# Later counts for the waits that hold GpSimd's gathers behind the transposes in a deformable convolution

## Chip, core and metric

The kernel runs on one core of one Trainium2 chip. The metric is the device time of one execution in microseconds (us). Engines are named as the profile names them: PE is TensorE (PEld its weight loads), DVE is VectorE, ACT is ScalarE, POOL is GpSimd, SP is SyncE.

## What is computed

The input x has the shape (16, 64, 64, 64): 16 images of 64 channels and 64 x 64 pixels, in float32. Two residual blocks follow each other. The first is group norm, a 1x1 convolution to 128 channels, a depthwise 3x3 convolution whose kernel is computed for each image, mish, and a 1x1 convolution back. The second is the one around the change, a modulated deformable convolution:

```python
x = x + _L0_conv_ref(_gn(x), ...)
x = x + _L1_conv_ref(_gn(x), ...)
...
offset = _conv2d(x, w_off, b_off)
mask = jax.nn.sigmoid(_conv2d(x, w_mask, b_mask))
xd = _deform_conv(x, offset, mask, w_def)
cat = jnp.concatenate([xd, offset, mask], axis=1)
z = jnp.einsum('bihw,oi->bohw', cat, w_1x1[:, :, 0, 0]) + b_1x1[None, :, None, None]
...
return jax.nn.silu(z)
```

Inside `_deform_conv` each of the nine taps of a pixel is read at a fractional place: four neighbouring pixels (corners) are gathered, weighted, added and multiplied by the mask.

## The kernel before

The second block of an image b (0 to 15) is cut into eight chunks g (0 to 7) of 512 pixels; q = 8b + g numbers them from 0 to 127. A chunk has nine taps k (0 to 8). A table in HBM, `patch_table`, holds for each pixel the patch that one gather fetches.

For each chunk and tap the work passes through four engines:

- **POOL** (line 381) issues four gathers of 128 pixels each, 4608 in all, in the order of the chunks and taps, into the buffer `gat` of that tap. `gat` has ten buffers: one for each of the taps 0 to 7, and two that tap 8 uses in turn.
- **DVE** (`sample`, line 1084) waits for the gather of tap k, multiplies it by its weights (line 1096), and then adds the four corners of tap k-1 (`add_corners`, line 1081). So the corners of a tap are added after the multiply of the next tap. Between the taps, DVE does work for other images: `group` runs through a plan, a list of pairs (units, step), and does `step` once that many taps of the chunk are sampled.
- **PE** (`transposes`, line 541, matmul at line 545) transposes the taps in pairs, when DVE has added the corners of both: pair p holds taps 2p and 2p+1, and tap 8 alone is the fifth. Each of the five raises the semaphore `tap_mm` by one. It starts at GROUPS = 5, so after transposes p of chunk q it stands at 5q + 5 + p + 1.
- **ACT** copies the result out of PSUM, and PE multiplies it by the weights.

The plans around the change are those of DVE. In the chunks 1 to 3 of an image (`PLAN_BLOCK0`) the following stands among the nine taps: the product and residual of the first block for the next image, its depthwise convolution in three parts after taps 2, 3 and 5, and statistics. Chunk 0 has most of that, chunk 4 (`PLAN_NORM`) the group norm, and chunks 5 to 7 (`PLAN_PREPARE`) little beside the sampling coordinates (`points`) at the last. The images 14 and 15 have less of it or nothing, since no image, or only one, is left to prepare. SP loads x for a later image (1 MB twice) at the start of chunk 0.

POOL's order is fixed by its own instructions: image, chunk, tap. Ahead of some taps it waits for `tap_mm`; `THROTTLE` says ahead of which taps and for which count above 5q. As counts 1 to 5 above 5q are the five transposes of chunk q-1, and counts 6 and 7 those of pairs 0 and 1 of chunk q itself, `THROTTLE` is the distance that POOL keeps from DVE.

Of the kernel before, what the change touches and what calls it, by code (L numbers as in the profile page):

```python
# [41 lines left out]
GROUPS = PAIRS + 1  # L42
# [47 lines left out]
MEAN, VAR, POOL, UNITS, KERN = 400, 401, 402, 403, 404  # L90
MATH_STEPS = 17
IDX_STEP = 11
THROTTLE = {0: 1, 2: 2, 4: 3, 6: 4, 7: 5}
REC_SLOT = 16 * NCH // 2
LAST = (TR * PW - PIX) // 2
FIRST_ROWS = 16
# [6 lines left out]
def build(nc, ins, out):  # L103
# [5 lines left out]
    with ExitStack() as ctx:  # L109
# [252 lines left out]
        def _(pool):  # L362
# [4 lines left out]
            def image(b):  # L367
# [4 lines left out]
                for two in range(0, NCH // 2):  # L372
                    for i in range(2):
                        q = b * NCH + two * 2 + i
                        pool.wait_ge(ixu_done, q + 1)
                        for k in range(KK):
                            if k in THROTTLE:
                                pool.wait_ge(tap_mm, q * GROUPS + THROTTLE[k])
                            slot = k + i if k == KK - 1 else k
# [884 lines left out]
```

## Time and profile before

| | us |
|---|---|
| median of 3 runs | 5932.31 |
| lowest and highest | 5929.5 and 5934.33 |
| the profiled execution | 5934.56 |
| its span, first to last instruction | 5932.7 |

| engine | busy us | share of the span |
|---|---|---|
| DVE | 5011.4 | 84% |
| POOL | 4384.7 | 74% |
| PE | 2878.0 | 49% |
| ACT | 1687.2 | 28% |

The time is that of the core. Busy time leaves out register, branch and semaphore instructions and the issue of DMAs; an engine whose share is below all of the span can still be the one that sets the end, if the rest of its time goes to the steps between its instructions.

### The profile page before, as it was taken

Reading aid. Unit: us, or ns where it says so; the run is one execution under the profiler, and the core shown is the slowest. Engines: PE = TensorE matmul, PEld = TensorE weight load, DVE = VectorE, ACT = ScalarE, POOL = GpSimd, SP = SyncE. Lnnn points to the kernel's source line nnn. Section 1 sums busy time; section 2 is a strip of 40 time slices with the busy share of each in tenths; the row PEclk is TensorE's granted clock in tenths of the full one; section 3 lists DMA queues with packets and bytes.
Section 4 is the critical chain, followed back from the end, with each engine's and each line's share of the span. In section 5 each row is a group of like instructions: output and inputs, shape, how many; then the busy total and the mean of one; then the engine's idle time right before and its main releaser. Section 6 shows DMA issues by size and latency. Waiting matters only on the chain.

```text
span 5932.7 us, 27541 instructions
## 1 busy us (share of the span) xinstructions
PE 2878.0 (49%) x7284; PEld 1064.4 (18%) x7284; DVE 5011.4 (84%) x4373; ACT 1687.2 (28%) x2375; POOL 4384.7 (74%) x4614
## 2 busy tenths in 40 slices
PE   8463463634536355373643636345363543635323
PEld 3121121211112121121211212112121211211101
DVE  4988979789797887979889797897979879797666
ACT  3332322323223232232323323222232322323100
POOL 1777777777777777777777777777777777777776
PEclk8776575756757566675765757567575676757655
DMA  3344343443434434344343434434344343433333
GB/s 88 101 120 125 109 137 107 123 121 115 130 108 122 121 118 126 108 122 122 119 124 109 128 116 123 122 112 133 106 123 122 115 129 108 122 115 118 113 108 100
DMA packets 306947, 695.25 MB, mean 117 GB/s; under 512 B 79172, under 2 KB 148580, under 8 KB 304548
## 3 DMA queue, kind: packets, MB, share of 16 engines
q0 software_dynamic: 221184, 604.27, 33.7%
q1 hardware_dynamic: 85606, 89.22, 6.2%
q8 instruction: 57, 0.93, 0.1%
q14 instruction: 100, 0.82, 0.0%
HBM read 639.06 MB, written 54.12 MB: 117 GB/s over the span
## 4 chain that ended last, share of the span: by engine, by line
POOL 65%; issue 22%; DVE 9%; PE 2%; DMA 1%; ACT 0%; POOLq 0%; DVEq 0%; SPq 0%
POOL gat L381 65%; DVE pairs L1081 3%; DVE gat L1096 2%; DVE conv_ps L971 2%; DMA gat<-patch_table,ixu 1%; DVE stat L997 0%; DVE xb L995 0%; DVE single L1081 0%; PE tap_ps L545 0%; PE conv_ps L519 0%; PE conv_ps L451 0%; DVE conv_ps L968 0%; DVE stat L908 0%; DVE uc L974 0%; DVE np L1019 0%
## 5 line engine op out<-in xcount | busy, mean ns | idle before, releaser
L381 POOL DMA_INDIRECT gat<-patch_table,ixu x4608 | 4377.1, 950 | 1533.0 <-issue 1397.6
L1096 DVE TENSOR_TENSOR gat<-gat,wgt_ps 128x1024 f32<-128x1024 f32 x1152 | 1399.2, 1216 | 698.0 <-DMA gat<-patch_table,ixu 686.4
L1081 DVE TENSOR_REDUCE pairs<-gat 128x256 f32<-128x1024 f32 x1024 | 1937.2, 1892 | 0.0
L545 PE MATMUL tap_ps<-ident,pairs 128*128 128x128 f32 x2048 | 515.7, 400 | 2811.3 <-DVE pairs L1081 2810.9
L801 ACT ACTIVATE val<-tap_ps 128x512 f32<-128x512 f32 x512 | 305.4, 597 | 2608.7 <-PE tap_ps L545 2607.8
L545 PEld LDWEIGHTS tap_ps<-ident,pairs 128*128 128x128 f32 x2048 | 331.8, 199 | 3249.7 <-DVE pairs L1081 3237.3
L553 PE MATMUL z_ps<-val,w_pair 128*64 128x512 f32 x1024 | 883.8, 961 | 3.4 <-ACT val L801 3.4
L971 DVE SCALAR_TENSOR_TENSOR conv_ps<-xh,kb,conv_ps 128x1024 f32<-128x1024 f32 x480 | 617.8, 1287 | 12.7
L519 PE MATMUL yo_ps<-np,w_om 128*41 128x512 f32 x804 | 362.8, 601 | 6.2 <-DVE xb L995 4.8
L519 PE MATMUL conv_ps<-np,w_om 128*41 128x512 f32 x732 | 344.6, 622 | 0.0
L1081 DVE TENSOR_REDUCE single<-gat 128x256 f32<-128x1024 f32 x128 | 244.3, 1909 | 0.0
L553 PEld LDWEIGHTS z_ps<-val,w_pair 128*64 128x64 f32 x1024 | 137.0, 189 | 156.7 <-issue 151.6
L805 ACT ACTIVATE cat<-tap_ps 64x256 f32<-64x256 f32 x256 | 96.9, 378 | 224.9 <-PE tap_ps L545 221.7
L442 PE MATMUL xh_ps<-n_z,w_in 64*128 64x512 f32 x120 | 115.6, 1062 | 88.9 <-DVE n_z L898 88.8
L1107 DVE TENSOR_TENSOR n_z<-n_z,xb 64x512 f32<-64x512 f32 x128 | 86.9, 679 | 78.5 <-ACT n_z L810 78.5
L555 PE MATMUL z_ps<-cat,w_last 105*64 105x512 f32 x256 | 141.0, 632 | 0.0
L519 PEld LDWEIGHTS yo_ps<-np,w_om 128*41 128x41 f32 x804 | 93.6, 119 | 254.9 <-issue 246.6
L697 ACT ACT_TABLE_LOAD x59 | 75.7, 1283 | 200.2 <-DVE uc L974 200.2
L810 ACT ACTIVATE n_z<-z_ps,bn_shift,bn_scale 64x512 f32<-64x512 f32 x128 | 99.0, 774 | 109.7 <-PE z_ps L555 109.1
L756 ACT ACTIVATE omc<-yo_ps,vec 32x512 f32<-32x512 f32 x67 | 45.4, 677 | 273.5 <-PE yo_ps L519 273.5
L519 PEld LDWEIGHTS conv_ps<-np,w_om 128*41 128x41 f32 x732 | 84.1, 122 | 213.1 <-issue 211.6
L756 ACT ACTIVATE omc<-conv_ps,vec 32x512 f32<-32x512 f32 x61 | 41.4, 678 | 247.6 <-PE conv_ps L519 247.6
(181 smaller groups left out, 3053.6 us busy)
## 6 DMA issues: line engine op xcount, KB each, us to landing
gat<-patch_table,ixu POOLq DMA_INDIRECT x4608, 2.7
xb<-in_x SPq DMA_DIRECT2D x31, 1024.0 KB, 9.8
patch_table<-rec SPq DMA_DIRECT2D x120, 256.0 KB, 2.7
out<-n_z SPq DMA_DIRECT2D x128, 128.0 KB, 2.3
patch_table<-np SPq DMA_DIRECT2D x2, 1072.5 KB
patch_table<-gat SPq DMA_DIRECT2D x8, 256.0 KB, 2.5
patch_table<-rec_l SPq DMA_DIRECT2D x16, 97.0 KB
xb<-in_x SPq DMA_DIRECT2D x2, 512.0 KB, 6.2
```

The lines of the kernel that those rows point to most:

```text
L381: pool.indirect_dma_start(gat[:, slot, t * 2 * REC:(t + 1) * 2 * REC], None, table_rows, bass.IndirectOffsetOnAxis(ixu[:, i, k, t:t + 1], ...
L442: pe.matmul(hidden_ps(n, j)[:, :], w_in[C:, :], n0[C:, j, :], start=True, stop=True).then_inc(xh_mm, 1)
L519: m = pe.matmul((om_ps, yo_ps)[j][0:OM, :], w_om[:, i, :], inner(np1, 0, 128, c * ROWS + 2 * (i // 3), i % 3), start=(i == 0), stop=(i == 5))
L545: m = pe.transpose(tap_ps[p % 2][:, t * 128:(t + 1) * 128], pairs[:, p, t, :] if p < PAIRS else single[:, t, :], ident[:, :])
L553: pe.matmul(z_ps[0:C, :], w_pair[:, p, :], val[:, p % 2, :], start=(p == 0), stop=False).then_inc(z_mm, 1)
L555: pe.matmul(z_ps[0:C, :], w_last[:, :], cat[0:C + OM, b % 2, span(g)], start=False, stop=True).then_inc(z_mm, 1)
L801: act.activation(val[:, p % 2, :], tap_ps[p % 2][:, :], ACT.Copy).then_inc(tap_done, 1)
L805: act.activation(cat[0:C, b % 2, span(g)].rearrange("p (t h x) -> p t h x", h=2, x=128)[:, :, h, :], tap_ps[PAIRS % 2][C * h:C * h + C, 0: ...
L810: act.activation(zs[:, :], z_ps[0:C, :], ACT.Silu, bias=bn_shift[:, :], scale=bn_scale[:, :]).then_inc(zs_done, 1)
L971: dve.scalar_tensor_tensor(acc, src, kb[:, k:k + 1], acc, ALU.mult, ALU.add).then_inc(conv_sum, 1)
L1081: dve.tensor_reduce(total, gat[:, slot(q, k), :].rearrange("p (t d c) -> p t c d", t=TILES, d=4), mybir.AxisListType.X, ALU.add).then_inc( ...
L1096: dve.tensor_tensor(patch, patch, wk.unsqueeze(2).to_broadcast([128, TILES * 4, C]), ALU.mult).then_inc(scaled, 1)
```

## The change

One line, a table of five numbers, is changed:

```diff
-THROTTLE = {0: 1, 2: 2, 4: 3, 6: 4, 7: 5}
+THROTTLE = {0: 3, 2: 4, 4: 5, 6: GROUPS + 1, 8: GROUPS + 2}
```

Ahead of the taps of chunk q, POOL waits for these transposes:

| ahead of tap | before | with the change |
|---|---|---|
| 0 | pair 0 of chunk q-1 | pair 2 of chunk q-1 (taps 4 and 5) |
| 2 | pair 1 of chunk q-1 | pair 3 of chunk q-1 (taps 6 and 7) |
| 4 | pair 2 of chunk q-1 | tap 8 of chunk q-1 |
| 6 | pair 3 of chunk q-1 | pair 0 of chunk q (taps 0 and 1) |
| 7 | tap 8 of chunk q-1 | no wait |
| 8 | no wait | pair 1 of chunk q (taps 2 and 3) |

No instruction of any engine is added, removed or moved; the number of waits stays at five for a chunk. What the instruction order shows is the wait that goes from tap 7 to tap 8. These are POOL's gathers for the second chunk of the first image, in the program before (x7 are seven more gathers; the first row is the first gather of tap 0, and a row with waits is the first gather of its tap):

```order
L381 DMA gat<-patch_table,ixu 128x256 [waits tap_mm,ixu_done]
L381 DMA gat<-patch_table,ixu 128x256 x7
L381 DMA gat<-patch_table,ixu 128x256 [waits tap_mm]
L381 DMA gat<-patch_table,ixu 128x256 x7
L381 DMA gat<-patch_table,ixu 128x256 [waits tap_mm]
L381 DMA gat<-patch_table,ixu 128x256 x7
L381 DMA gat<-patch_table,ixu 128x256 [waits tap_mm]
L381 DMA gat<-patch_table,ixu 128x256 x3
L381 DMA gat<-patch_table,ixu 128x256 [waits tap_mm]
L381 DMA gat<-patch_table,ixu 128x256 x7
```

And the same gathers in the changed program:

```order
L381 DMA gat<-patch_table,ixu 128x256 [waits tap_mm,ixu_done]
L381 DMA gat<-patch_table,ixu 128x256 x7
L381 DMA gat<-patch_table,ixu 128x256 [waits tap_mm]
L381 DMA gat<-patch_table,ixu 128x256 x7
L381 DMA gat<-patch_table,ixu 128x256 [waits tap_mm]
L381 DMA gat<-patch_table,ixu 128x256 x7
L381 DMA gat<-patch_table,ixu 128x256 [waits tap_mm]
L381 DMA gat<-patch_table,ixu 128x256 x7
L381 DMA gat<-patch_table,ixu 128x256 [waits tap_mm]
L381 DMA gat<-patch_table,ixu 128x256 x3
```

The last wait of the chunk stands four gathers (one tap) later; the counts of all five are those of the table above.

## Rows read from the trace of the kernel before

**Rows 1.** The page, part 1: busy time, share and instructions of each engine.

```profile
PE 2878.0 (49%) x7284; PEld 1064.4 (18%) x7284; DVE 5011.4 (84%) x4373; ACT 1687.2 (28%) x2375; POOL 4384.7 (74%) x4614
```

**Rows 2.** The page, part 4: the chain that ended last, shares of the span.

```profile
POOL 65%; issue 22%; DVE 9%; PE 2%; DMA 1%; ACT 0%; POOLq 0%; DVEq 0%; SPq 0%
```

**Rows 3.** Costliest groups: busy us, mean ns of one, idle us before them, releaser.

```profile
L381 POOL DMA_INDIRECT gat<-patch_table,ixu x4608 | 4377.1, 950 | 1533.0 <-issue 1397.6
```

**Rows 4.** Waits of POOL: us in total, times, longest us.

```profile
POOL gat L381 <- PE tap_ps L545: 14.0, 19, 4.8
```

**Rows 5.** Windows of image 9, chunks 3 and 6: busy us of each engine.

```profile
3526.00:3571.00 45.00, 14.68 (x32) 5.22 (x32) 44.52 (x38) 12.44 (x15) 34.05 (x36) 0.58 0.35 108
...
3661.00:3706.00 45.00, 36.10 (x121) 12.29 (x118) 28.35 (x21) 20.90 (x33) 34.06 (x36) 0.96 0.45 132
```

**Rows 6.** Timeline, image 0: start us, length us. A wait of POOL and its transposes.

```profile
290.97 1.12 PE L545 MATMUL tap_ps<-ident,pairs 128*128 128x128 f32 x4 [13.39 <-DVE pairs L1081]
...
292.36 0.94 POOL L381 DMA_INDIRECT gat<-patch_table,ixu  x1 [4.80 <-PE tap_ps L545]
```

**Rows 7.** Timeline, image 9, chunk 0: transposes of pair 0, first gather of tap 6.

```profile
3420.71 1.12 PE L545 MATMUL tap_ps<-ident,pairs 128*128 128x128 f32 x4 [18.91 <-DVE pairs L1081]
3421.07 0.96 POOL L381 DMA_INDIRECT gat<-patch_table,ixu  x1 [0.30 <-issue]
```

**Rows 8.** Chunk 1: gather of tap 0; chunk 0's pair 2; multiply of tap 1.

```profile
3436.09 0.94 POOL L381 DMA_INDIRECT gat<-patch_table,ixu  x1 [0.30 <-issue]
...
3441.45 1.12 PE L545 MATMUL tap_ps<-ident,pairs 128*128 128x128 f32 x4 [8.04 <-DVE pairs L1081]
...
3453.08 1.22 DVE L1096 TENSOR_TENSOR gat<-gat,wgt_ps 128x1024 f32<-128x1024 f32 x1
```

**Rows 9.** Chunk 2: gather of tap 0; chunk 1's pair 2; multiply of tap 1.

```profile
3481.07 0.94 POOL L381 DMA_INDIRECT gat<-patch_table,ixu  x1 [0.30 <-issue]
...
3486.42 1.11 PE L545 MATMUL tap_ps<-ident,pairs 128*128 128x128 f32 x4 [8.03 <-DVE pairs L1081]
...
3498.64 1.21 DVE L1096 TENSOR_TENSOR gat<-gat,wgt_ps 128x1024 f32<-128x1024 f32 x1
```

**Rows 10.** Chunk 3: gather of tap 0; chunk 2's pair 2; multiply of tap 1.

```profile
3526.24 0.95 POOL L381 DMA_INDIRECT gat<-patch_table,ixu  x1 [0.30 <-issue]
...
3531.99 1.11 PE L545 MATMUL tap_ps<-ident,pairs 128*128 128x128 f32 x4 [8.03 <-DVE pairs L1081]
...
3544.25 1.21 DVE L1096 TENSOR_TENSOR gat<-gat,wgt_ps 128x1024 f32<-128x1024 f32 x1
```

**Rows 11.** Chunk 4: gather of tap 0; chunk 3's pair 2.

```profile
3571.26 0.94 POOL L381 DMA_INDIRECT gat<-patch_table,ixu  x1 [0.30 <-issue]
...
3577.59 1.12 PE L545 MATMUL tap_ps<-ident,pairs 128*128 128x128 f32 x4 [8.03 <-DVE pairs L1081]
```

**Rows 12.** The page, part 6: gathers, median us from issue to landing.

```profile
gat<-patch_table,ixu POOLq DMA_INDIRECT x4608, 2.7
```

**Rows 13.** Chunk 4 of images 2 and 12: gather of tap 0, chunk 3's pair 2.

```profile
1040.24 0.95 POOL L381 DMA_INDIRECT gat<-patch_table,ixu  x1 [0.30 <-issue]
...
1047.20 1.12 PE L545 MATMUL tap_ps<-ident,pairs 128*128 128x128 f32 x4 [8.03 <-DVE pairs L1081]
...
4654.47 0.95 POOL L381 DMA_INDIRECT gat<-patch_table,ixu  x1 [0.30 <-issue]
...
4660.15 1.11 PE L545 MATMUL tap_ps<-ident,pairs 128*128 128x128 f32 x4 [8.03 <-DVE pairs L1081]
```

**Rows 14.** Chunk 4 of image 0: gather of tap 0, chunk 3's pair 2.

```profile
317.37 0.94 POOL L381 DMA_INDIRECT gat<-patch_table,ixu  x1 [0.30 <-issue]
...
336.55 1.12 PE L545 MATMUL tap_ps<-ident,pairs 128*128 128x128 f32 x4 [8.04 <-DVE pairs L1081]
```

**Rows 15.** Chunk 4 of image 14: gather of tap 0, chunk 3's pair 2.

```profile
5377.99 1.11 PE L545 MATMUL tap_ps<-ident,pairs 128*128 128x128 f32 x4 [8.03 <-DVE pairs L1081]
5378.17 0.94 POOL L381 DMA_INDIRECT gat<-patch_table,ixu  x1 [0.30 <-issue]
```

## Prediction

> **What bounds the kernel now.** I read the busy times first. DVE looks like the bound, with 84% against POOL's 74% [rows 1]. The chain that ended last says otherwise: 65% of the span is POOL's and 22% is "issue", the time in which POOL waits for nothing that the profile shows [rows 2]. The costliest groups join the two: a gather takes 950 ns, and of the idle time ahead of the 4608 gathers 1397.6 us is issue, 0.30 us for each [rows 3]. So POOL issues a gather every 0.95 + 0.30 = 1.25 us whatever the others do: 5.0 us for a tap, 45.0 us for a chunk, 4608 x 1.25 = 5760 us in all. The waits show that it hardly ever has to stop: transposes held it for 14.0 us in the whole run, and that includes the usual 0.30 us ahead of each of 19 gathers [rows 4]. A line that never stops can't be shortened by waits; each stop that is added lies on the path, unless POOL would have stopped anyway.
>
> How far behind is DVE? The windows by chunk show two kinds. In chunk 3 of image 9 DVE is busy for 44.52 of 45 us, in chunk 6 for 28.35; POOL issues 36 gathers in both [rows 5]. So DVE keeps up in chunks 5 to 7 and falls behind in chunks 0 to 4, by as much as POOL's old waits let it. The reader should look there.
>
> **The change part by part.** Five waits a chunk stay five, with no other instruction; I cost a wait that is already met at nothing, since a POOL gather with a met wait has the usual 0.30 us ahead of it [rows 7 to 11]. What counts is how late a new condition is. Behind a waiting gather stand all later gathers of POOL, and behind those DVE.
>
> The delay from the end of the transposes to POOL's start is 292.36 - (290.97 + 1.12) = 0.27 us [rows 6].
>
> Ahead of tap 0 the new condition is pair 2 of the chunk before, which needs the multiply of tap 6. I carry one image through, image 9. S is POOL's shift against the old trace, D is DVE's.
>
> - Chunk 0, tap 6 waits for pair 0 of its own chunk: 3420.71 + 1.12 + 0.27 = 3422.10, against a start at 3421.07 [rows 7]. S = 1.0.
> - Chunk 1, tap 0: 3441.45 + 1.12 + 0.27 = 3442.84, against 3436.09 [rows 8]. S = 6.75, the large stop of the image. DVE doesn't feel it at tap 0 but at tap 1. The last gather of tap 1 ends 9.70 us after the first of tap 0 (seven intervals of 1.25, and 0.95), and lands 1.8 us after that: 2.7 from issue to landing [rows 12], of which 0.95 is its own length. That is 3436.09 + 9.70 + 1.8 + 6.75 = 3454.34, against a multiply at 3453.08 [rows 8]. D = 1.26.
> - Chunk 2, tap 0: the condition stands at 3486.42 + 1.11 + 0.27 = 3487.80, 6.73 after POOL's old start, and moves with D: S = 6.73 + 1.26 = 7.99. Tap 1 lands at 3481.07 + 9.70 + 1.8 + 7.99 = 3500.56, against 3498.64 [rows 9]. D = 1.92.
> - Chunk 3: 3531.99 + 1.11 + 0.27 - 3526.24 = 7.13, so S = 9.05. Tap 1 lands at 3546.79 against 3544.25 [rows 10]. D = 2.54.
> - Chunk 4: 3577.59 + 1.12 + 0.27 - 3571.26 = 7.72, so S = 10.26 [rows 11].
>
> After that DVE catches up with POOL, as it does in the old trace, and follows it at the landing of each gather; both are then shifted alike, no condition is late in chunks 5 to 7, and the next image starts as this one did. The waits ahead of taps 2 and 4 cost nothing: they ask for taps whose gathers were issued before the stop at tap 0, so POOL comes later by S and the condition only by the D of the chunk before. Those ahead of taps 6 and 8 in chunks 1 to 4 ask for taps of their own chunk; POOL comes to them later by S and DVE by D, 5.5 us or more less, which covers a condition that is as late as the one of chunk 0 [rows 7]. The old waits that go (counts 1 to 5) were met, and give nothing back.
>
> So image 9 costs 10.3 us. Image 2 is behind by 1047.20 + 1.12 - 1040.24 = 8.08 at the stop of chunk 4, image 12 by 4660.15 + 1.11 - 4654.47 = 6.79 [rows 13]; image 9, without the 0.27, by 7.45, lies midway. Images 1 to 13 cost 13 x 10.3 = 134 us.
>
> Image 0 is further behind: 336.55 + 1.12 + 0.27 - 317.37 = 20.57 at chunk 4 [rows 14]. With a D of 1.3, as image 9 had after its first stop, that is 21.9. POOL's old stops in this image (4.8 was the longest [rows 4]) lie mostly ahead of that place and are in its time already; I take 1 off for what comes after it: 21. Image 14 is behind by only 5377.99 + 1.11 - 5378.17 = 0.93 [rows 15]; with 0.27 and image 9's D of 2.54 that is 3.7, and I take 4. Image 15 prepares no image, so its DVE has the taps alone and I take nothing.
>
> The sum is 134 + 21 + 4 = 159. The profiled execution took 5934.56, so 6093.6; the median is 2.2 lower, hence **6092 us**, slower by 2.7%.
>
> The least certain price is the landing, since it sets D. From below: if a late gather didn't delay DVE at all, image 9 would cost 7.7, and the sum would be 13 x 7.7 + 20 + 1 = 121, or 6053. From above: with 2.7 us counted from the gather's end, D grows to 2.2, 3.7 and 5.2, and image 9 costs 7.72 + 5.24 = 13.0, the sum 13 x 13.0 + 23 + 6 = 198, or 6130. I take 1.8, the row's median.
>
> The Trainium skill (DMA: Bandwidth & Descriptors, Anatomy of one DMA) gives a DMA of this path about 2.0 us and its bytes over 436 GB/s; for the 128 x 256 float32 of a gather, 131 KB, an estimate of 2.3 us, against the 2.7 of [rows 12]. By its figure an image would cost 8.9 in place of 10.3, an estimated 18 us less in the sum, or 6074; the row decides, since it is this very gather.
>
> **The rivals.**
>
> *Each chunk pays anew.* If DVE were held by every stop in full, the condition of the next chunk would be as late as before, and the stops would add up: 6.8 + 6.7 + 7.1 + 7.7 = 28 for an image, 13 x 28 + some 90 for image 0 + 5 = 460, or 6390 us. For it speaks that POOL and DVE do wait for each other in a ring. Against it: DVE has its data long before it needs them in chunks 1 to 4, the multiply of tap 1 coming 3453.08 - 3445.79 = 7.3 us after the gather's end [rows 8]; it decides if that cover is below 1.8. 6%.
>
> *The cover is enough.* Three to four taps between POOL and DVE are 15 to 20 us, and a gather needs 2.7 [rows 12]; if DVE had to be no further behind than that, nothing would change: 5932. Against it stand the four conditions, each 6.4 us or more late [rows 8 to 11]. 3%. The Trainium skill (Trainium Kernel Development and Optimization, Best Practices) asks to double-buffer for performance; by that rule the shorter lead, which still overlaps gathers and compute, costs nothing. The trace disagrees where DVE is 44.52 of 45 us busy [rows 5], for there the buffers cover DVE's lateness and not the transfer.
>
> *Gathers become cheaper*, the rival on the other side. If a gather is dearer while many are on their way, then POOL, held nearer to DVE, could issue faster and repay its stops. The place is line 381; it decides at 159 us / 4608 = 35 ns for a gather: at 915 ns and less the kernel isn't slower, at 900 it takes 5934 + 159 - 230 = 5863. Against it: 36 gathers take 34.05 us in chunk 3, where POOL is furthest ahead, and 34.06 in chunk 6, where DVE follows closely [rows 5]. 1%.
>
> *The counts don't bite.* `tap_mm` starts at 5; were it ahead of what I think by one, the conditions would be those of the pair before. Then the time is near 5932 too; I put 1% on it.
>
> **How the numbers follow.** My forecast has 89%. Its bounds by the landing are 6053 and 6130; images that are worse than image 9 could add a little above. I give 6060 to 6135, which leaves out the rivals and the far ends. The chances: slower by over 0.2% (about what a measurement of this kernel can tell from no change) 0.95; within it 0.04, of the two cases of no change; faster 0.01.
>
> **What would show it.** In the changed profile POOL's wait for the transposes should rise from 14.0 to some 190 us (the stops, and the 0.30 us that each already had), nearly all ahead of tap 0 in chunks 1 to 4: the first of an image some 6 us, then three of about 1. The gather's mean should stay near 950 ns, DVE's busy time near 5011, and DVE should still be busy all the time in chunks 1 to 3. It is wrong if the stops of chunks 2 to 4 are as large as that of chunk 1, if stops show ahead of taps 2, 4 or 8 in images 1 to 13, or if gathers get shorter.

## The result and the profile after

The changed kernel takes 6136.2 us (median of 8 runs, 6133.1 to 6137.63) against 5933.27 us (median of 8), a ratio of 1.0342 with a 95% interval of 1.0331 to 1.0354. It is slower, as forecast, but by 203 us where 159 were forecast, just above the end of the range. The profiled execution took 6147.57 us with a span of 6145.8, some 11 above the median; where two traces are compared below, the difference is that of the spans, 6145.8 - 5932.7 = 213.1 us.

The page of the changed kernel, the rows that answer to [rows 1 to 3]: the busy times, the chain, and the group of gathers.

```profile
PE 2872.4 (47%) x7284; PEld 1059.1 (17%) x7284; DVE 5014.3 (82%) x4373; ACT 1690.3 (28%) x2375; POOL 4411.1 (72%) x4614
...
POOL 43%; DVE 32%; issue 16%; DMA 5%; PE 3%; ACT 0%; POOLq 0%; DVEq 0%; SPq 0%
...
L381 POOL DMA_INDIRECT gat<-patch_table,ixu x4608 | 4403.5, 956 | 1719.3 <-issue 1382.5
```

And its waits of POOL, which answer to [rows 4]:

```profile
POOL gat L381 <- issue: 1382.5, 4528, 2.2
POOL gat L381 <- PE tap_ps L545: 215.8, 79, 9.9
```

These rows hold the whole difference. The waits for transposes rose from 14.0 to 215.8 us, by 201.8. The issue time fell by 15.1, as 60 gathers more have their 0.30 us counted with a wait (one stop of 2.2 us is counted under issue). The gathers themselves rose from 4377.1 to 4403.5, by 26.4. That makes 201.8 - 15.1 + 26.4 = 213.1 us. About half of the 26.4 is not the change's: in this execution the median gather of the whole trace takes 949 ns against 946 before, and 4608 x 3 ns are 14 us, about what the profiled execution took above the median. In the run with tap 0 alone, below, whose profiled execution took 6133.08 us, the median gather takes 946 ns again, and the gathers 4389.6 us, 12.5 more than before.

DVE has the same work, and the chain shows where the loss is made: DVE's share of it rose from 9% to 32%, as the path now runs through DVE each time POOL stops.

The window of chunk 1 of image 9, POOL's gathers from its tap 0 to the next:

```profile
3576.00:3623.00 47.00, 15.32 (x33) 5.47 (x34) 44.85 (x38) 12.73 (x16) 34.16 (x36) 0.61 0.34 101
```

The chunk takes 47 us in place of 45, and POOL is busy for hardly more of it than before, 34.16 us against 34.05 [rows 5]. Two stops of this image, in order of time: that of chunk 1 and that of chunk 2 with the gathers behind it.

```profile
3574.88 1.12 PE L545 MATMUL tap_ps<-ident,pairs 128*128 128x128 f32 x4 [8.04 <-DVE pairs L1081]
3576.75 0.95 POOL L381 DMA_INDIRECT gat<-patch_table,ixu  x1 [6.46 <-PE tap_ps L545]
...
3621.57 1.11 PE L545 MATMUL tap_ps<-ident,pairs 128*128 128x128 f32 x4 [8.03 <-DVE pairs L1081]
...
3623.43 0.95 POOL L381 DMA_INDIRECT gat<-patch_table,ixu  x1 [1.85 <-PE tap_ps L545]
...
3624.69 0.95 POOL L381 DMA_INDIRECT gat<-patch_table,ixu  x1 [0.30 <-issue]
3625.83 0.67 DVE L1107 TENSOR_TENSOR n_z<-n_z,xb 64x512 f32<-64x512 f32 x1
3625.94 1.38 POOL L381 DMA_INDIRECT gat<-patch_table,ixu  x1 [0.30 <-issue]
```

The pattern is the forecast one, a large stop in chunk 1 and small ones behind it: without the usual 0.30 us they are 6.2 us and three of 1.6, where the prediction had 5.75 and three of about 1.15. The stop at tap 6 of chunk 0 is 0.61 us, 0.31 without the usual, where 1.0 was forecast.
```profile
L378 POOLq EVENT_SEMAPHORE  x2: 17/17/17, 3576.0 to 3622.7; - x2
```

And the third gather behind the stop takes 1.38 us, beside DVE's `finish` (line 1107), which began 0.11 us ahead of it. In the chunks 2, 3 and 4 of images 1 to 13 the third gather is as long nearly every time; in chunk 1 it isn't, and no `finish` follows that stop.

### The profile page after: what moved, and what is told of

It is laid out like the page before. It is cut to its first block, busy times and chain, and to the rows that moved or that the text cites. A ratio compares the mean times of both kernels' runs of the same rounds, so it can differ in the third digit from the quotient of the medians.

```text
span 6145.8 us, 27541 instructions
## 1 busy us (share of the span) xinstructions
PE 2872.4 (47%) x7284; PEld 1059.1 (17%) x7284; DVE 5014.3 (82%) x4373; ACT 1690.3 (28%) x2375; POOL 4411.1 (72%) x4614
## 4 chain that ended last, share of the span: by engine, by line
POOL 43%; DVE 32%; issue 16%; DMA 5%; PE 3%; ACT 0%; POOLq 0%; DVEq 0%; SPq 0%
POOL gat L381 43%; DVE pairs L1081 11%; DVE conv_ps L971 9%; DVE gat L1096 7%; DMA gat<-patch_table,ixu 5%; PE tap_ps L545 1%; DVE uc L974 1%; DVE stat L997 1%; DVE xb L995 1%; DVE conv_ps L968 1%; PE conv_ps L519 0%; PE xh_ps L442 0%; PE conv_ps L451 0%; PE yo_ps L442 0%; DVE wgt L1057 0%
## 5 line engine op out<-in xcount | busy, mean ns | idle before, releaser
L381 POOL DMA_INDIRECT gat<-patch_table,ixu x4608 | 4403.5, 956 | 1719.3 <-issue 1382.5
```

Source lines behind the costliest of these rows:

```text
L381: pool.indirect_dma_start(gat[:, slot, t * 2 * REC:(t + 1) * 2 * REC], None, table_rows, bass.IndirectOffsetOnAxis(ixu[:, i, k, t:t + 1], ...
```

## Experiments

The first theory was that the two new prices are all that the sum lacked: a wait that shares its gather with a second wait costs 0.48 us more, and DVE's `finish` costs the third gather 0.44. The rivals were that a long stop, or the place at tap 0, makes both.

**The order of the two waits.** Ahead of tap 0 POOL also waits for the indices (`ixu_done`). Their order is changed:

```diff
-                        pool.wait_ge(ixu_done, q + 1)
                         for k in range(KK):
                             if k in THROTTLE:
                                 pool.wait_ge(tap_mm, q * GROUPS + THROTTLE[k])
+                            if k == 0:
+                                pool.wait_ge(ixu_done, q + 1)
```

> The changed kernel with POOL's two waits ahead of tap 0 in the other order: first the transposes (tap_mm), then the indices (ixu_done). Theory: of the two waits one costs a step of its own, which is why POOL starts 0.75 us after the transposes at tap 0 and 0.27 us at the other taps. With the transposes first or last this delay changes: if it falls to 0.27, four stops of an image are 0.48 shorter each, 14 x 4 x 0.48 = 27 us, so about 6109 us; if the order is the wrong one it stays. Rival: the 0.75 belongs to tap 0 or to a long stop whatever the order, 6136 us and 0.75 us again.

It took 6089.56 us, ratio 1.0265 (1.0251 to 1.0279) to the kernel before. The same stop, chunk 2 of image 9 (the lines of the code are one further down):

```profile
3588.06 1.12 PE L546 MATMUL tap_ps<-ident,pairs 128*128 128x128 f32 x4 [8.04 <-DVE pairs L1082]
...
3589.45 0.94 POOL L382 DMA_INDIRECT gat<-patch_table,ixu  x1 [1.46 <-PE tap_ps L546]
...
3591.95 0.95 POOL L382 DMA_INDIRECT gat<-patch_table,ixu  x1 [0.30 <-issue]
3592.32 0.68 DVE L1108 TENSOR_TENSOR n_z<-n_z,xb 64x512 f32<-64x512 f32 x1
```

The delay is 3589.45 - 3589.18 = 0.27 us, as the theory says, and it is 0.27 at all 60 stops ahead of tap 0; the rival falls. The gather now waits for the transposes itself, as at the other taps. But 47 us went, not 27. The third gather tells why: POOL now starts 0.48 us earlier against DVE, so `finish` begins 0.37 us after the third gather has begun, and the gather takes 0.95 us. One edit took away both prices.

**`finish` in another place.** The plan of chunks 1 to 3 puts it a tap earlier:

```diff
-               (7, "ln"), (7, "x_stats"), (8, "tanh"), (8, "finish"))
+               (7, "finish"), (7, "ln"), (7, "x_stats"), (8, "tanh"))
```

> The changed kernel with DVE's addition of x to the chunk before (finish, an operation that reads two tiles in SBUF) moved in chunks 1 to 3 from behind tap 7's multiply to behind tap 6's. Theory: the third gather after a stop takes 1.38 us in place of 0.95 because this operation runs beside it. Then it is 0.95 again: 3 x 0.44 us in 13 or 14 images, 17 to 20 us, about 6117 us. Rival: the third gather is long because POOL has stopped ahead of it; then 6136 us, and 1.38 us again.

It took 6117.13 us, ratio 1.0313 (1.0299 to 1.0327), 19 us less than the changed kernel, as expected. The stop is as before the edit, and the third gather is short:

```profile
3602.93 0.67 DVE L1107 TENSOR_TENSOR n_z<-n_z,xb 64x512 f32<-64x512 f32 x1
3603.07 1.11 PE L545 MATMUL tap_ps<-ident,pairs 128*128 128x128 f32 x4 [8.04 <-DVE pairs L1081]
...
3604.93 0.95 POOL L381 DMA_INDIRECT gat<-patch_table,ixu  x1 [1.94 <-PE tap_ps L545]
...
3607.44 0.95 POOL L381 DMA_INDIRECT gat<-patch_table,ixu  x1 [0.30 <-issue]
```

**Both edits.**

> Both edits together on the changed kernel. Theory: the two prices are all that the sum of the prediction lacked, so the time comes near the prediction's 6092 us: 6136 - 27 - 19 = 6090. Rival: the sum lacked something else, and the time stays at 6110 or above.

It took 6088.49 us, ratio 1.0264 (1.025 to 1.0278): within 4 us of the predicted 6092. The second edit adds nothing to the first, since there `finish` no longer falls on the start of a gather. So of the 47 us some 28 are the delay (6117.13 - 6088.49 = 28.6, where the third gather is short in both) and 19 the gathers.

**What in `finish` holds the gather.** In its old place, the operation adds a tile in PSUM in place of x, so that the output lacks the last residual:

```diff
+                    if q > 1:
+                        dve.wait_ge(oc_done, q + 1 if g == 0 else q)
...
-                dve.tensor_tensor(oc[:, :], zs[:, :], xb[0:C, b % 2, span(g)], ALU.add).then_inc(oc_done, 1)
+                dve.tensor_tensor(oc[:, :], zs[:, :], wgt_ps[0:C, :], ALU.add).then_inc(oc_done, 1)
```

> The changed kernel, with DVE's finish in its old place but adding a tile in PSUM in place of x in SBUF (the output then lacks the last residual; DVE waits once a chunk for its own finish, long met). Theory: what lengthens the third gather is that the operation reads two tiles in SBUF and is under way as the gather starts; with one of them in PSUM the gathers take 0.95 us, and the time is that of the run with finish moved, about 6117 us. Rival: any DVE operation at that moment does it; then 1.38 us and 6136 us.

It took 6113.24 us. (The kernel before, measured again beside this run and three of those below, all but tap 0 and the two with less work for DVE, took 5945.05 us, 12 more than elsewhere; the cause stays open. The ratio to it is 1.028, 1.0265 to 1.0294.) The trace is the clearer answer:

```profile
3600.99 1.11 PE L545 MATMUL tap_ps<-ident,pairs 128*128 128x128 f32 x4 [8.03 <-DVE pairs L1081]
3602.86 0.95 POOL L381 DMA_INDIRECT gat<-patch_table,ixu  x1 [1.95 <-PE tap_ps L545]
...
3605.25 0.67 DVE L1109 TENSOR_TENSOR n_z<-n_z,wgt_ps 64x512 f32<-64x512 f32 x1
3605.36 0.94 POOL L381 DMA_INDIRECT gat<-patch_table,ixu  x1 [0.30 <-issue]
```

The stop is 1.95 us, the delay 0.76, and the operation has the same length and begins the same 0.11 us ahead of the third gather; the gather takes 0.94 us. So in `finish` it is the second tile in SBUF that holds the gather, not a DVE operation as such.

**Tap 0 alone.** Only the count ahead of tap 0 is new:

```diff
-THROTTLE = {0: 1, 2: 2, 4: 3, 6: 4, 7: 5}
+THROTTLE = {0: 3, 2: 2, 4: 3, 6: 4, 7: 5}
```

> The kernel before with only the count ahead of tap 0 changed from 1 to 3; taps 2, 4, 6 and 7 wait as before. Theory: the wait ahead of tap 0 makes nearly the whole loss, since once it holds POOL the others are met: what the changed kernel loses at tap 6 of chunk 0 (1 us an image) is lost at the next tap 0 instead. About 6136 us. Rival: the waits ahead of taps 2, 4, 6 and 8 cost something of their own; then 15 to 60 us less.

6133.23 us, ratio 1.0345 (1.0331 to 1.0359): the whole loss. What the changed kernel loses at tap 6 of chunk 0 is lost here at the next tap 0.

**All but tap 0.**

```diff
-THROTTLE = {0: 3, 2: 4, 4: 5, 6: GROUPS + 1, 8: GROUPS + 2}
+THROTTLE = {0: 1, 2: 4, 4: 5, 6: GROUPS + 1, 8: GROUPS + 2}
```

> The changed kernel with the old count 1 ahead of tap 0, the new counts ahead of taps 2, 4, 6 and 8. Theory: what holds is DVE's lateness at each place, so the stops move to tap 2 (and taps 6 and 8 of chunk 0 and 1), where the transposes of pair 3 were 3.8 to 5.4 us late in the old trace; carried through as the prediction did, with 0.27 us at each stop, that makes about 91 us: 6024 us. Rival: the loss belongs to tap 0, the start of a chunk with its two waits; then it is near 5933.

6020.35 us against the expected 6024; to the 5945.05 measured beside it the ratio is 1.0126 (1.011 to 1.0142), while its span of 6017.0 is 84 us over the 5932.7 of before, where 91 were expected. The stops have moved to tap 2, as expected. So the waits behind tap 0 cost nothing only while tap 0 holds.

**The last two alone.** As the kernel before, but with pairs 0 and 1 of the chunk itself ahead of taps 6 and 8:

```diff
-THROTTLE = {0: 3, 2: 4, 4: 5, 6: GROUPS + 1, 8: GROUPS + 2}
+THROTTLE = {0: 1, 2: 2, 4: 3, 6: GROUPS + 1, 8: GROUPS + 2}
```

> The changed kernel with the old counts 1, 2 and 3 ahead of taps 0, 2 and 4, and the new ones ahead of taps 6 and 8 (pairs 0 and 1 of the chunk itself). Theory: with nothing holding POOL at tap 0 these are late by about 1 us in chunks 0 to 3 of an image, once carried through 35 us in all (half of it in image 0), so 35 us over the kernel before. Rival: they cost nothing, as in the changed kernel, where the stop at tap 0 comes first in all chunks but 0.

5964.79 us against 5930.77, ratio 1.0058 (1.0044 to 1.0072): 34 us, where 35 were expected. By the trace nearly all stops lie ahead of tap 6 in chunk 0 and tap 8 in chunk 3; of the 30.6 us that they add, image 0 alone has 13.6.

**One transpose less everywhere.**

```diff
-THROTTLE = {0: 3, 2: 4, 4: 5, 6: GROUPS + 1, 8: GROUPS + 2}
+THROTTLE = {0: 2, 2: 3, 4: 4, 6: 5, 8: GROUPS + 1}
```

> The changed kernel with each count one lower (2, 3, 4, 5 and GROUPS + 1 ahead of taps 0, 2, 4, 6 and 8), so that POOL may be two taps further ahead. Theory: what a wait costs is how late its transposes were in the old trace; pair 1 ended some 5 us before POOL's tap 0 in images 1 to 13, and only in image 0 would it hold: about 10 us over the kernel before (0.2%). Rival: each step nearer costs about the same share, half the loss, 100 us.

5942.14 us against 5930.77, ratio 1.0018 (1.0009 to 1.0027): 11 us. The stops of this run are all in image 0, as expected. There is no even share for each step; the price sets in where the transposes are late.

**Less work for DVE.** In both kernels DVE's depthwise convolution is cut, which leaves out most of six of its nine taps:

```diff
-                        dve.scalar_tensor_tensor(acc, src, kb[:, k:k + 1], acc, ALU.mult, ALU.add).then_inc(conv_sum, 1)
+                        rows = 2 * ROWS if k < 3 else 1
+                        dve.scalar_tensor_tensor(acc[:, 0:rows, :], src[:, 0:rows, :], kb[:, k:k + 1], acc[:, 0:rows, :], ALU.mult, ALU.add).then_inc(conv_sum, 1)
```

> The changed kernel with DVE's depthwise convolution cut: taps 3 to 8 of its nine work on one row in place of sixteen (images 1 to 15), some 7 us less for DVE in a chunk of 0 to 3. Theory: the stops come from DVE's lateness in chunks 0 to 4, and with this cover they nearly vanish; 20 to 40 us (mostly image 0) over the same cut in the kernel before. Rival: a lead of three to four taps is itself too short for POOL, the gather, DVE and PE in a ring; then it stays near 6100.

> The kernel before with the same cut of DVE's depthwise convolution. Theory: POOL's issue alone bounds the kernel before, so that 7 us less for DVE in some 60 chunks, 400 us of work, change nothing: 5925 to 5934 us. Rival: DVE shares the bound; then some tens of us or more are gained.

They took 5958.22 us with the new counts and 5931.65 with the old, 27 apart in place of 203. The waits of POOL with the new counts, then with the old:

```profile
POOL gat L381 <- PE tap_ps L545: 36.6, 27, 9.9
```

```profile
POOL gat L381 <- PE tap_ps L545: 3.0, 10, 0.3
```

DVE is busy for 4661.5 us in the second, 350 less than in [rows 1], and its 5931.65 us are the usual time of the kernel before; against the 5945.05 measured beside it it is 0.9978 (0.9969 to 0.9987), which I don't count as a gain. So DVE isn't the bound of the kernel before, POOL's issue is; and the loss of the change comes from DVE being late. A lead of three to four taps is enough for the ring as such.

## Why the prediction was right in kind and short in size

- *POOL's issue bounds the kernel, and every stop is lost for good*: held. The three terms of POOL's own rows make the whole difference, and 350 us less of DVE's work changed nothing in the kernel before.
- *DVE's lateness in chunks 0 to 4 sets the stops, one large and three small, nearly all at tap 0*: held. Of image 9's four stops at tap 0 each is where it was forecast, and tap 0 alone makes the whole loss. Shown also by the cut of DVE's work, which took away all but 27 us of the loss.
- *Old waits give nothing back, taps 2, 4 and 8 cost nothing in images 1 to 13*: held but for one stop of 0.88 us in image 8.
- *0.27 us from the transposes to POOL*: this is the step that failed. The row was one of tap 4, which has a single wait; the gather of tap 0 has two, which the instruction order ahead of the prediction shows, and there it is 0.75. The term was too small by 0.48 in each of four stops of an image, carried along through S and D, which is the 28 us that the order of the waits gave back.
- *The gather's mean stays near 950 ns*: failed too, though less than the 956 of the profiled execution says, 3 ns of which are in all its gathers; in the run with tap 0 alone the mean is 953. I priced a gather by its mean, and looked only for a gain from fewer of them on their way. In the old trace `finish` met the start of a gather now here, now there; behind a stop POOL and DVE keep the same distance in every chunk, so that they meet each time: 3 x 0.44 us in each image, the 19 us that another place for `finish` gave back. Some meetings of the old trace went, so the gathers cost 12.5 us more than in the kernel before (4389.6 - 4377.1).
- *The landing of 1.8 us*, which I held for the least certain price: it was right. In the changed trace DVE waits for it behind each stop; in chunk 1 of image 9 the multiply of tap 1 starts 3588.23 - (3585.51 + 0.95) = 1.77 us after the end of the tap's last gather. With both edits the time is 6088.49 against 6092. So the range was built about the wrong term.

```profile
3585.51 0.95 POOL L381 DMA_INDIRECT gat<-patch_table,ixu  x1 [0.30 <-issue]
...
3588.23 1.22 DVE L1096 TENSOR_TENSOR gat<-gat,wgt_ps 128x1024 f32<-128x1024 f32 x1 [1.64 <-DMA gat<-patch_table,ixu]
```

- *The first and the last images*: image 0 came near, its stops grew by 20.6 us where 21 were forecast. Image 14 did not: its four stops, at tap 0 of chunks 1 to 4, make 8.2 us, less the usual 0.30 of each, where 4 were forecast. Only some 2 us of that are the delay. The prediction gave it image 9's D, but in the old trace DVE already waits there for the landing of tap 1 in chunks 1 to 4 (0.78 to 0.96 us each), so it has no cover, and each stop reaches it in full.
- *Of the rivals*, none came about for the kernel as a whole. Image 14 alone paid anew in each chunk; in the images 1 to 13 DVE had its data well before it needed them, as [rows 8] show for image 9, and took over only a part of each stop. The cover wasn't enough to make the change free, the counts bite, and gathers became longer, not cheaper.

## What to carry to other kernels

Where one engine issues without a pause and bounds a kernel, price a new wait by how late its condition is in the old trace at that very place, carry the delay through to the next place, and look at what the waiting instruction waits for besides: here the wait that was met last was better put first, where the gather waits for it itself, and the order of two waits was worth 47 of 203 us, 28 of them by the delay. A stop also sets the phase between two engines, so that a collision that was irregular can come at every stop. No variant here beat the kernel before: depth that looks unused by the transfers was covering another engine's lateness.

## What the hardware showed that I had not expected

- With two waits ahead of a POOL gather, the order in the program decides what the last one costs: 0.75 us from the transposes to the gather with the transposes waited for last, 0.27 with them first, at all 60 stops ahead of tap 0 in each of the two programs but one of the first (1.05 us).
- A gather that begins while `finish`, a DVE operation with two tiles in SBUF, is under way is held by it. Over the old trace the gather's length runs with the overlap. Three places, the second in the changed trace: the operation ends 0.35, 0.56 and 0.59 us after the gather's start, and the gather takes 1.18, 1.38 and 1.41 us, so that it ends 0.82 to 0.83 us after the operation each time; a `finish` that begins after the gather leaves it at 0.95. Which other operations do the same isn't settled by their tiles in SBUF: in image 9 of the old trace a gather that began 0.20 us before the end of a product of line 1057, with two, took 0.95 us, and one that began 0.24 us before the end of line 1038, with one, took 1.06 us.

In the trace before, image 8, two of these meetings:

```profile
3030.52 0.68 DVE L1107 TENSOR_TENSOR n_z<-n_z,xb 64x512 f32<-64x512 f32 x1
3030.85 1.18 POOL L381 DMA_INDIRECT gat<-patch_table,ixu  x1 [0.30 <-issue]
...
3040.98 0.69 DVE L1107 TENSOR_TENSOR n_z<-n_z,xb 64x512 f32<-64x512 f32 x1 [4.97 <-ACT n_z L810]
3041.08 1.41 POOL L381 DMA_INDIRECT gat<-patch_table,ixu  x1 [0.30 <-issue]
```
